# A two-layer graph and expert kernel: node features staged in a buffer of their own, small tiles at the first layer's start and the second layer's end

## The diff under test

The normalized rows are staged in `work` and no longer in the weights' buffer, and the one-hots, features and hidden buffers then live in `work`. The first layer's weights are loaded from ScalarE's queue after chunk 3 of the table and no longer after the last store. ScalarE scales all 7 blocks of a chunk; VectorE, no longer GpSimd, makes the low halves. The edge constants come behind the table. The first layer's tiles are [2, 2, 3, 3], nine of 4, [2, 1] (before: eleven of 4, [2, 2, 1]); the second layer's are eight of 4, eight of 2, [1] (before as layer 0). The hidden buffers go from 4 to 3. The last table rows of layer 0 are stored ahead of layer 1's weight loads. The weights' magnitudes, their reduction on GpSimd and the scales come at earlier groups in layer 0.

```diff
-ENDS = (([], [2, 2, 1]), ([], [2, 2, 1]))
+ENDS = (([2, 2, 3, 3], [2, 1]), ([], [2] * 8 + [1]))
-XA = 4
-LEAD = 1200
+LEAD = 1700
+HB = 3
+AHEAD = 2
+WLOAD = 3
...
-        wbuf = sb("wbuf", [P, (2 * NX + 1) * SLOT[0]])
+        wbuf = sb("wbuf", [P, (2 * NX + AHEAD) * SLOT[0]])
-        x0 = wbuf[:, 0:sh.NROW * D].rearrange("p (j d) -> p j d", d=D)
+        work = sb("work", [P, sh.NROW * D])
+        x0 = work[:, :].rearrange("p (j d) -> p j d", d=D)
...
-                self.at_mags = ((3, 4, 6, 7), (2, 3, 4, 5))[i]
-                self.at_scales = (10, 8)[i]
-                self.at_reduce = 10
+                self.at_mags = ((0, 0, 0, 1), (2, 3, 4, 5))[i]
+                self.at_scales = (4, 8)[i]
+                self.at_b2 = (7, 11)[i]
+                self.at_reduce = (3, 10)[i]
...
-            sp.dma_start(L[0].raw(0, NX), a["w1_0"]).then_inc(L[0].w1_loaded, 16)
-            sp.dma_start(L[0].raw(NX, NX), a["w2_0"]).then_inc(L[0].w2_loaded, 16)
...
+                results(l.NT - 1)
                 if l.i == 0:
                     sp.wait_ge(l.hid_used, l.M * l.NT)
                     sp.dma_start(L[1].raw(0, NX), a["w1_1"]).then_inc(L[1].w1_loaded, 16)
                     sp.dma_start(L[1].raw(NX, NX), a["w2_1"]).then_inc(L[1].w2_loaded, 16)
-                results(l.NT - 1)
...
-            for i in range(NX7):
-                pool.wait_ge(s_t0h, i + 1)
-                pool.tensor_tensor(stg[i % 2][:, :, D:2 * D], x0[:, i * XR:(i + 1) * XR, :],
-                                   stg[i % 2][:, :, 0:D], ALU.subtract).then_inc(s_t0l, 1)
...
+            def t0_low(i):
+                dve.wait_ge(s_t0h, i + 1)
+                tt_(stg[i % 2][:, :, D:2 * D], x0[:, i * XR:(i + 1) * XR, :], stg[i % 2][:, :, 0:D],
+                    ALU.subtract).then_inc(s_t0l, 1)
...
             t0_moments(0)
-            t0_moments(1)
-            t0_normed(0)
...
+            t0_factors(0)
+            edge_extremes()
+            for i in range(1, NX7):
                 t0_moments(i)
-                t0_normed(i - 1)
-            t0_normed(NX7 - 1)
+                t0_factors(i)
+                t0_low(i - 1)
+                if i == 4:
+                    general_flag()
+            t0_low(NX7 - 1)
+            edge_constants()
...
             def t0_scaled(i):
                 act.wait_ge(s_t0r, i + 1)
-                for j in range(i * XR, i * XR + XA):
+                for j in range(i * XR, (i + 1) * XR):
...
+                if i == WLOAD:
+                    act.dma_start(L[0].raw(0, NX), a["w1_0"]).then_inc(L[0].w1_loaded, 16)
+                    act.dma_start(L[0].raw(NX, NX), a["w2_0"]).then_inc(L[0].w2_loaded, 16)
...
-                wait(act, l.hid_lo, l.M * t + n - 3)
+                k = l.M * t + n
+                wait(act, l.hid_lo, k - HB + 1)
```

More of the change, by code:

```diff
@@ L137, in build_program, with part_of_work @@
         SLOT = (KD * HC0 * P, KD * HC1 * P)
-        wbuf = sb("wbuf", [P, (2 * NX + 1) * SLOT[0]])
+        wbuf = sb("wbuf", [P, (2 * NX + AHEAD) * SLOT[0]])
         wbuf_h = wbuf[:, :].bitcast(F16)
-        x0 = wbuf[:, 0:sh.NROW * D].rearrange("p (j d) -> p j d", d=D)
+        work = sb("work", [P, sh.NROW * D])
+        x0 = work[:, :].rearrange("p (j d) -> p j d", d=D)
+        taken = [0]
+        def part_of_work(n):
+            taken[0] += n
+            assert taken[0] <= sh.NROW * D
+            return work[:, taken[0] - n:taken[0]]
         b1_0 = sb("b1_0", [P, NX, HC0])
@@ L164, in build_program @@
         drel = sb("drel", [P, NG, SUB])
-        rel = sb("rel", [P, 2, NG])
         base_i = [sb(f"base_i{i}", [P, NG], I32) for i in range(2)]
@@ L176, in build_program @@
         idx = sb("idx", [P, 1], I32)
-        ohbuf = sb("ohbuf", [P, 8 * SUB * W])
-        ohv = ohbuf[:, :].bitcast(F16)
+        ohbuf = part_of_work(8 * SUB * W)
+        ohv = ohbuf.bitcast(F16)
         oh0 = ohv[:, 0:4 * SUB * W].rearrange("p (r k n) -> p r k n", r=4, k=SUB)
         ohw0 = ohv[:, 4 * SUB * W:12 * SUB * W].rearrange("p (r k c n) -> p r k c n", r=4, k=SUB, c=2)
-        ohw1 = ohbuf[:, :].rearrange("p (r k n) -> p r k n", r=8, k=SUB)
+        ohw1 = ohbuf.rearrange("p (r k n) -> p r k n", r=8, k=SUB)
         acc = sb("acc", [P, 3, WACC])
@@ L189, in build_program @@
         xin = sb("xin", [P, SUB, D])
[L190 to L196, removed]
+        featT = part_of_work(KD * T).rearrange("p (k n) -> p k n", k=KD)
+        feat = part_of_work(SUB * D).bitcast(F16).rearrange("p (s d) -> p s d", s=SUB)
+        res = [part_of_work(SUB * D).rearrange("p (s d) -> p s d", s=SUB) for _ in range(2)]
+        xn = part_of_work(SUB * D).rearrange("p (s d) -> p s d", s=SUB)
+        xnT = [part_of_work(KD * T).bitcast(F16).rearrange("p (c k n) -> p c k n", c=2, k=KD) for _ in range(2)]
+        hid = [part_of_work(T) for _ in range(HB)]
+        hsc = [part_of_work(T).bitcast(F16).rearrange("p (c n) -> p c n", c=2) for _ in range(HS)]
         yT = sb("yT", [P, KD, T])
@@ L200, in build_program @@
         hT = sb("hT", [P, T])
-        hp = sb("hp", [P, SUB, P])
+        hp = part_of_work(SUB * P).rearrange("p (s d) -> p s d", s=SUB)
         t0st = sb("t0st", [P, XR, 6])
@@ L215, in build_program @@
         m4 = sb("m4", [P, 4, SUB])
-        gt = sb("gt", [P, SUB, NX, NX])
-        eq = sb("eq", [P, SUB, NX, NX])
+        gt, eq = (part_of_work(SUB * NX * NX).rearrange("p (s e j) -> p s e j", s=SUB, e=NX) for _ in range(2))
         mask = sb("mask", [P, SUB, NX])
@@ L228, in build_program @@
         wide = hT[:, 0:NG]
+        rel = yT[:, :, :].rearrange("p k n -> p (k n)")[:, T:T + 2 * NG].rearrange("p (l g) -> p l g", l=2)
         floor_s = xin[:, :, :].rearrange("p s d -> p (s d)")[:, 0:4 * NG].rearrange("p (a l g) -> p a l g", a=2, l=2)
@@ L248, in build_program @@
         s_const = sem("const_loaded")
+        s_dst = sem("dst_loaded")
         s_edge = sem("edges_loaded")
@@ L259, in build_program @@
         s_t0r = sem("t0_scaled")
-        s_t0n = sem("t0_normed")
         s_t0a = sem("t0_act_normed")
@@ L307, in __init__ @@
                 self.scales_ready = s("scales_ready")
+                self.b2_ready = s("b2_ready")
                 self.w_hi = s("w_hi")
@@ L391, in raw @@
             def raw(self, k, n=1):
-                return wbuf[:, (k + 1) * self.slot:(k + 1 + n) * self.slot]
+                return wbuf[:, (k + AHEAD) * self.slot:(k + AHEAD + n) * self.slot]
             def part(self, k, j):
@@ L428, in _ @@
         def _(sp):
[L429 to L432, removed]
             xv = a["x"].rearrange("(p j) d -> p j d", p=P)
@@ L444, in _ @@
             t0_load(0)
+            sp.dma_start(dst_s, a["dst"]).then_inc(s_dst, 16)
+            sp.dma_start(w0_s, a["w0"]).then_inc(s_dst, 16)
             t0_load(1)
+            t0_load(2)
+            sp.dma_start(floor_s[:, :, :, :], a["floor"]).then_inc(s_const, 16)
+            t0_load(3)
+            sp.dma_start(src_s[:, :], a["src"]).then_inc(s_edge, 16)
+            sp.dma_start(w1_s[:, :], a["w1"]).then_inc(s_edge, 16)
             for dst, s in ((ident, "ident"), (iota, "iota"), (lower, "lower"),
@@ L449, in _ @@
                 sp.dma_start(dst, a[s]).then_inc(s_const, 16)
-            for i in range(2, NX7):
+            for i in range(4, NX7):
                 t0_load(i)
@@ L528, in _ @@
                 sp.wait_ge(s_t0w[q], 16 * ((NX7 + 1 - q) // 2))
+            sp.wait_ge(s_ready, 1)
             general_store(L[0])
@@ L560, in _ @@
             pool.partition_all_reduce(extr, ext, P, RMAX).then_inc(s_extr, 1)
-            for i in range(NX7):
-                pool.wait_ge(s_t0h, i + 1)
-                pool.tensor_tensor(stg[i % 2][:, :, D:2 * D], x0[:, i * XR:(i + 1) * XR, :],
-                                   stg[i % 2][:, :, 0:D], ALU.subtract).then_inc(s_t0l, 1)
-            pool.wait_ge(s_edge, 64)
+            pool.wait_ge(s_edge, 32)
             pool.wait_ge(s_flag, 1)
@@ L809, in _ @@
                     sum_first(l, [g])
-                pe.wait_ge(l.scales_ready, 1)
+                pe.wait_ge(l.b2_ready, 1)
                 if l.i == 0:
@@ L895, in _, with edge_extremes @@
             dve.memset(eps_t[:, 1:2], EPS / (XS * XS))
[L898 to L904, removed]
+            def edge_extremes():
+                dve.wait_ge(s_dst, 32)
+                link(dve.tensor_copy(flat(dst_f[:, :, :]), dst_s))
+                link(ts_(drel[:, :, :], dst_f[:, :, :], -1.0, None, ALU.mult))
+                dve.reduce_max(ext[:, 0:NG], dst_f[:, :, :], AX)
+                dve.reduce_max(ext[:, NG:2 * NG], drel[:, :, :], AX)
+                dve.tensor_reduce(ext[:, 2 * NG:2 * NG + 1], w0_s, AX, ALU.max,
+                                  apply_absolute_value=True).then_inc(s_ext, 1)
             def t0_moments(i):
@@ L915, in t0_moments, with t0_factors @@
                 last.then_inc(s_t0m, 1)
-            def t0_normed(i):
+            def t0_factors(i):
                 dve.wait_ge(s_t0s, i + 1)
```

(75 more changed lines are left out.)

## The program it belongs to

```
x = x + gnn0(layernorm(x))   # h = sum over edges of layernorm(x)[src] * w1 by dst, / degree; [h, feat] @ W.T + b
x = x + moe0(layernorm(x))   # 8 experts, D -> 512 -> D, relu, the best 2 of 8 by a softmax of their gates
x = x + gnn1(layernorm(x))   # h = relu(x @ Wp.T + bp); agg = sqrt(sum of w * (h**2)[src] by dst); h @ W1.T + agg @ W2.T + biases
x = x + moe1(layernorm(x))   # 8 experts, D -> 256 -> D, gelu, the best 2 of 8; out = x + experts
```

## The kernel as it stood

| | us |
|---|---|
| median of 3 runs | 3157.06 (3156.41 to 3168.08) |
| the profiled execution, its own time | 3168.03 |
| its span in the trace | 3166.1 |
| TensorE matmul busy | 2388.9 (75%) |
| VectorE busy | 1811.6 (57%) |
| GpSimd busy | 1679.2 (53%) |
| ScalarE busy | 1132.5 (36%) |

### Profiler output for the unedited kernel

The page is one execution under the profiler, slowest core; times in us unless marked ns, Lnnn a source line. Parts: engine busy times, 40 slices in busy tenths (PEclk is TensorE's granted clock), DMA queues, the critical chain, the costliest instruction groups (busy, mean ns, idle before and its releaser), DMA issues.

```text
span 3166.1 us, 44173 instructions
## 1 busy us (share of the span) xinstructions
PE 2388.9 (75%) x16195; PEld 1414.4 (45%) x16325; DVE 1811.6 (57%) x4532; ACT 1132.5 (36%) x1835; POOL 1679.2 (53%) x1678
## 2 busy tenths in 40 slices
PE   0136889988989899899999424567777777877897
PEld 0123444544545445444568323334444444444456
DVE  8454767666767667576676323345445444544566
ACT  3022343433443444434556201123323233323356
POOL 3666455454564555544320367666666666666620
PEclk9997999999999999999999655688888888888899
DMA  5532233232332332322220212122212222122110
GB/s 215 202 90 87 78 90 89 86 93 77 94 94 82 92 92 87 99 76 73 70 59 10 99 42 58 42 54 59 61 50 55 60 60 61 51 55 59 53 31 18
DMA packets 115778, 237.82 MB, mean 75 GB/s; under 512 B 30290, under 2 KB 69452, under 8 KB 115044
## 3 DMA queue, kind: packets, MB, share of 16 engines
q0 software_dynamic: 66560, 163.68, 18.6%
q1 hardware_dynamic: 48996, 71.26, 6.5%
HBM read 209.16 MB, written 25.67 MB: 74 GB/s over the span
## 4 chain that ended last, share of the span: by engine, by line
PE 45%; DVE 18%; another core or an unknown queue 17%; issue 12%; ACT 5%; DMA 1%; POOL 1%; DVEq 0%; ACTq 0%; SPq 0%; POOLq 0%
PE psH L686 16%; PE psY L717 15%; PE psM L781 3%; PE psE L676 3%; DVE hsc L1293 3%; DVE hid L1287 3%; ACT hid L1476 2%; PE psE L668 2%; DVE acc L1126 1%; ACT hsc L1484 1%; PE psM L733 1%; DVE wbuf L1034 1%; PE psE L670 1%; DVE mag L980 1%
## 5 line engine op out<-in xcount | busy, mean ns | idle before, releaser
L593 POOL DMA_INDIRECT ring<-table,src_s x1664 | 1649.5, 991 | 1306.4 <-issue 610.1
L717 PE MATMUL psY<-hsc,wbuf 128*128 128x512 f16 (+2 forms) x4032 | 959.4, 370 | 236.3 <-DVE acc L1126 123.0
L686 PE MATMUL psH<-xnT,wbuf 128*128 128x512 f16 (+2 forms) x4032 | 947.7, 371 | 55.1 <-issue 36.5
L1476 ACT ACTIVATE hid<-psH,b,scl 128x512 f32<-128x512 f32 (+2 forms) x672 | 485.9, 723 | 1064.7 <-PE psH L686 533.2
L1287 DVE TENSOR_TENSOR hid<-hid,psC 128x512 f32<-128x512 f32 (+2 forms) x672 | 415.6, 618 | 609.3 <-ACT hid L1476 295.6
L717 PEld LDWEIGHTS psY<-hsc,wbuf 128*128 128x128 f16 x4032 | 392.4, 101 | 717.9 <-issue 171.0
L686 PEld LDWEIGHTS psH<-xnT,wbuf 128*128 128x128 f16 x4032 | 384.1, 104 | 401.1 <-issue 125.2
L1293 DVE TENSOR_TENSOR hsc<-hid,hsc 128x512 f16<-128x512 f32 (+2 forms) x672 | 415.4, 618 | 0.4 <-ACT hsc L1484 0.3
L1484 ACT ACTIVATE hsc<-hid 128x512 f16<-128x512 f32 (+2 forms) x672 | 381.3, 567 | 25.7 <-DVE hid L1287 24.7
L676 PE MATMUL psE<-ohbuf,ring 128*128 128x40 f32 x1664 | 256.8, 310 | 67.8 <-issue 46.0
L676 PEld LDWEIGHTS psE<-ohbuf,ring 128*128 128x128 f32 x1664 | 268.2, 233 | 87.3 <-issue 50.4
(11 more groups left out here) (161 smaller groups left out, 1862.3 us busy)
## 6 DMA issues: line engine op xcount, KB each, us to landing
ring<-table,src_s POOLq DMA_INDIRECT x1664
wbuf<-w_in SPq DMA_DIRECT2D x2, 4096.0 KB
wbuf<-x_in SPq DMA_DIRECT2D x7, 896.0 KB, 12.3
table<-ring SPq DMA_DIRECT2D x7, 896.0 KB, 3.6
feat<-table SPq DMA_DIRECT2D x11, 512.0 KB
xin<-x_in SPq DMA_DIRECT2D x11, 512.0 KB
x_d<-x SPq DMA_DIRECT2D x11, 512.0 KB
xin<-x_d SPq DMA_DIRECT2D x11, 512.0 KB
```

The source lines that it names most:

```text
L593: pool.indirect_dma_start(out=l.ring[:, g % l.R, k, :], out_offset=None, in_=l.table, in_offset=bass.IndirectOffsetOnAxis(ap=src_s[:, c:c ...
L686: last = mm(psH[n % 2][:, 0:l.TT[t]], l.w1(e, i, k, c), x[:, j, k, 0:l.TT[t]], start=(k == 0 and m == 0), stop=(k == KD - 1 and m == 2))
L717: last = mm(psY[d][:, 0:l.TT[t]], l.w2(e, i, c, d), h[:, j, 0:l.TT[t]], start=False, stop=(n == l.M - 1 and m == 2))
L1476: f(hid[n % 4][:, 0:l.TT[t]], psH[n % 2][:, 0:l.TT[t]], (ACT.Relu, ACT.Gelu)[l.i], scale=l.un_up, bias=l.b1[:, n // l.HC, n % l.HC:n % l.H ...
```

## Timing with the edit

Change in run time: +0.58%.

The changed kernel took 3181.39 us (median of 11 runs, 3172.60 to 3191.39), the kernel before 3162.22 us in its 11 runs beside it: a ratio of 1.0058, with a 95% interval of 1.0040 to 1.0077. It is slower by about 19 us, where 76 us less were forecast. The profiled execution after took 3187.28 us, with a span of 3185.5 us.

The account below looks back on a forecast made before the run. It took layer 0 as waiting for gathers first, then bound by TensorE, and layer 1 as paced by gathers until about 2950 us. Gains of 35 + 6 + 35 = 76 us gave 3080 us, range 3030 to 3130 in 8 of 10 cases.

Parts of the forecast that it names:

- so what the start gains is kept up to the layer's end: Layer 0 after its beginning: TensorE is the bound there, so the net 35 us won early would last.
- The cost of small tiles: Layer 0's beginning: one more tile and smaller ones cost TensorE about 12 us, an estimate.
- Start: Layer 0's beginning: 32 fewer gathers before the experts (about 51 us), first gather some 10 us earlier, less costs; net 35 us.
- The stop: Layer 0, group 3: GpSimd waits until VectorE has edge constants and magnitudes done, about 15 us lost, an estimate.
- Middle: Between the layers: the last table rows no longer queue behind weights, gaining about 6 us, an estimate.
- End: Layer 1's last tiles: about 50 us of expert work behind the last gather instead of 116; 35 of 66 us counted.
- The other side: Layer 1: tiles of 2 take 60 us each, eight lose about 100 us, giving 3180 us; slower overall had chance 0.05.

## Looking back

### Why the prediction was wrong

**The main cause.** The change is slower because of layer 0's smaller tiles (2, 2, 3 and 3 blocks at its start, 2 and 1 at its end): with them alone put back, the kernel took 0.9964 of the time before (0.9943 to 0.9986) instead of 1.0058, a difference of some 29 us. The constant LEAD, which belongs to the second tile, went back with them. Two kernels on one chip, alike in layer 0 but for these tiles, show where the loss arises: the small first tiles start the experts 57 us earlier (200.5 against 257.2 us) and then need 70 us more for the first ten blocks (395.2 against 324.7), so that they come out 14 us behind. At layer 1's first gather they are still 14 us behind (1768.5 against 1754.6), and 18 in two other kernels with the same first tiles. These single executions place 14 to 18 of the 29 us; the rest is not located, and ten executions of one kernel lie 17 to 32 us apart.

**The step that failed** is the sentence that layer 0 is later bound by TensorE, "so what the start gains is kept up to the layer's end". TensorE was busy some 90% of the stage, and the forecast read that as a bound. In a trial the kernel left out half of layer 0's gathers and TensorE summed the rest twice, so that its work stayed: a tile of 4 blocks fell from 125 to 110 us, TensorE's busy share rose from 92% to 99.5%, its granted clock from 0.97 to 1.00 of full speed, and the kernel took 0.931 of the time. So the stage is not bound by TensorE alone: its own work takes 110 us of a tile, and the gathers, tied to it through a ring of four groups (a group is four gathers), add 15. The early start moved only the first gather, by 6 us (81.3 to 75.1); from the first gather to the last it was 1557 us before and 1555 after. Smaller first tiles do not save gathers, they move them from before the experts to beside them: 218 instead of 181 are issued during the first ten blocks, at nearly the same time for each (1.81 and 1.79 us). With half the gathers the small tiles need 34 us more for the ten blocks (304.9 against 271.2) and not 70, so some 37 of the 70 us go with the gathers. Whether a larger ring would give these back was not tested.

The Trainium skill's page "Trainium Kernel Development and Optimization", under Best Practices, says to judge a kernel's distance to the roofline by MFU (the share of the peak arithmetic rate that is used) and by the busy share of TensorE's weight loads, not by that of its matmuls. This case agrees in part: matmuls at 90% (458.7 of 510.0 us) did not mean that TensorE was the bound, while weight loads stood at 48% (245.0). But once half the gathers were gone and matmuls filled 99.5% of the time, weight loads were still only at 55% (240.3 of 439.3 us), so their share does not tell the two cases apart.

**The cost of small tiles was mis-sized.** The forecast gave one more tile and smaller ones 12 us. With half the gathers, where tiles of 4 hardly leave TensorE idle, the small first tiles take 34 us more for the ten blocks: TensorE is busy 20 us longer (290.8 against 270.4) and idle 13 us longer. Ten more groups are summed meanwhile (54 against 44), at an estimated 1.24 us each by two tiles of 4 (109.7 us with 17 groups, 94.8 with 5), which is 12 us; by that the other 21 us are the small tiles' own. So even then their earlier start, 26 us here, brought nothing (0.9309 of the time before against 0.9310 with large tiles). What remains open is how those 21 us divide into waits for the gate and the normalization, partly filled short matmuls and a lower clock.

**Start.** Right in direction: the experts started 66 us earlier, more than the 46 us forecast for it (51 for fewer groups, 10 for the table, 15 lost while GpSimd stops at group 3). The stop took 7.4 us, and the first gather came 6 us earlier, not 10. For the reasons above the 35 us counted for the start became a loss.

**Middle.** Right: with the last table rows stored ahead of the weight loads, layer 1's first gather follows their store after 4.1 us (1794.8 to 1798.9) where it took 9.3 (1773.9 to 1783.2), and 6 us were forecast. The same gap is 3.7 to 4.1 us in the six further runs, which all keep this order; the move was not tested alone. This and the 6 us of the first gather would make 11 us, as much as the change gains once layer 0's tiles are put back (0.4%); that they are that gain is not shown.

**End.** Wrong: 50 us were forecast behind the last gather instead of 116, and 110.9 were measured against 120.0. The forecast counted how far ahead the groups are summed and left out that they are gathered further ahead: the ring of layer 1 holds eight groups, nearly the 8.5 of a tile of 2, and when the last gather was issued (3074.6 us) the experts were in the fourth tile from the end. It also left out that the kernel before already ends in tiles of 2, 2 and 1: behind the last sum nothing became shorter (62.2 us before, 63.8 after), and from the last gather to that sum it was 57.8 us before and 47.1 after. Meanwhile layer 1's gathers took 12.9 us longer. With layer 1's tiles alone put back the ratio was 1.0038 (1.0011 to 1.0065), not told apart from 1.0058 (1.0040 to 1.0077); the 35 us of gain are not there.

**The other side.** The forecast's way to 3180 us was tiles of 2 in layer 1 at 60 us each, from gate and normalization that short steps no longer hide and from one hidden buffer less. The time came out there by luck, not on that way: while gathers ran, these tiles took 49 to 57 us, and the loss lies in layer 0. The hidden buffer plays no part that shows either: with a fourth one back the ratio was 1.0068 (1.0039 to 1.0097).

### What to carry to other kernels

Starting a consumer earlier gains nothing by itself: here 57 us of earlier start were paid with 70 us more for the first ten blocks, and the feed's first and last issue stayed as far apart as they were (1557 and 1555 us). An engine at 90% is not proved to be the bound; leaving out half of the suspected feed while keeping the engine's work shows how much of the time goes with the feed. Before counting a shorter end, count what the ring holds behind the last transfer, and look at how the kernel ends already.

### What the runs showed of the hardware

Gathers of 128 rows are issued 1.25 us apart within a burst (0.95 us and 0.30 us between), but over layer 0 one is issued each 1.87 us, in both kernels. The record of a gather ends before its rows are there: the last of the first group's four gathers in the changed kernel was issued at 80.96 us and its record ends 0.95 us later, at 81.91; TensorE, waiting for the four, began at 84.33. The Trainium skill's page "Perfetto Trace Analysis", under DMA Instruction — SWDGE (GPSIMD), says that such a record ends when the descriptors are written and not when the data has moved; the trace agrees, with 2.4 us between.

With half the gathers, tiles of 4 in layer 0 are even: with large tiles throughout, eight in a row took 109.7 to 109.9 us, at a granted clock of 1.00. With all gathers most such tiles take 122 to 133 us in the kernels before and after, at a mean clock of 0.97 to 0.98.
